# Second attention of a convolution and attention network: projections in thirds between the score tiles, on rounded operands, and three score slots

**Trace summary.** How to read it: one execution, slowest core, us unless ns; L and a number is a source line. 1 busy time by engine, 2 the same in 40 slices (tenths; PEclk the granted TensorE clock), 3 DMA queues, 4 the chain that set the end, 5 groups by cost and what they waited for, 6 DMA issues and landing times.

```text
span 408.4 us, 5562 instructions
## 1 busy us (share of the span) xinstructions
PE 391.0 (96%) x1887; PEld 302.0 (74%) x1892; DVE 311.4 (76%) x699; ACT 279.5 (68%) x530; POOL 116.5 (29%) x113
## 2 busy tenths in 40 slices
PE   8899898999999999999999899999999999998994
PEld 3579895688777888888886688888887766645772
DVE  3798935768888988988899798898899265557745
ACT  1566654558598888888877788888888201457980
POOL 8200004440430730332132063574320000224015
PEclk9999999999999999999999999999999999999999
DMA  7990000000000000000000180000000000000002
GB/s 274 383 312 2 2 2 0 1 2 0 2 1 0 2 0 1 2 1 2 0 0 2 71 343 2 0 0 2 1 1 2 0 2 0 0 2 1 0 2 103
DMA packets 5262, 15.51 MB, mean 38 GB/s; under 512 B 690, under 2 KB 1906, under 8 KB 4978
## 3 DMA queue, kind: packets, MB, share of 16 engines
q1 hardware_dynamic: 4802, 14.19, 9.3%
q10 hardware_dynamic: 432, 0.97, 0.6%
HBM read 14.08 MB, written 1.08 MB: 37 GB/s over the span
## 4 chain that ended last, share of the span: by engine, by line
PE 83%; DVE 7%; ACT 4%; issue 3%; DMA 2%; DVEq 0%; SPq 0%; ACTq 0%
PE ps L1066 13%; PE ps L1068 13%; PE ps L1067 13%; PE ps L1050 13%; PE ps L1162 7%; PE ps L970 2%; PE ps L1002 2%; PE ps L1009 2%; DMA xq<-laid_x_queries 2%; DVE nmax_all L1520 2%; PE ps L827 2%; PE ps L936 2%; PE ps L912 2%; PE ps L959 1%; PE ps L990 1%
## 5 line engine op out<-in xcount | busy, mean ns | idle before, releaser
L706 ACT ACTIVATE exps<-ps,nmax_all 128x1024 bf16<-128x1024 f32 x128 | 142.8, 1115 | 32.5 <-DVE diag_all L1525 32.0
L1520 DVE TENSOR_REDUCE nmax_all<-ps 128x1 f32<-128x1024 f32 x128 | 156.6, 1224 | 7.1 <-PE ps L1068 5.5
L1066 PE MATMUL ps<-qT_hi,kT_hi 128*128 128x512 f32 x256 | 104.7, 409 | 2.2 <-ACT a_rows L723 1.1
L1068 PE MATMUL ps<-qT_hi,kT_lo 128*128 128x512 f32 x256 | 99.8, 390 | 0.0
L1067 PE MATMUL ps<-qT_lo,kT_hi 128*128 128x512 f32 x256 | 99.7, 390 | 0.0
L1066 PEld LDWEIGHTS ps<-qT_hi,kT_hi 128*128 128x128 f32 x256 | 48.1, 188 | 15.6 <-ACT exps L706 1.8
L1050 PE MATMUL ps<-xn,wqkv 128*128 128x342 f32 (+3 forms) x256 | 58.2, 379 | 0.0
L1067 PEld LDWEIGHTS ps<-qT_lo,kT_hi 128*128 128x128 f32 x256 | 48.1, 188 | 10.8 <-issue 0.2
L1068 PEld LDWEIGHTS ps<-qT_hi,kT_lo 128*128 128x128 f32 x256 | 48.0, 188 | 10.3
L487 POOL CAST qT_hi<-xq 128x1024 fp32r<-128x1024 f32 x15 | 15.6, 1040 | 132.5 <-ACT xq L696 132.5
L1050 PEld LDWEIGHTS ps<-xn,wqkv 128*128 128x128 f32 x256 | 42.6, 189 | 11.6 <-issue 1.2
(11 more groups left out here) (216 smaller groups left out, 560.2 us busy)
## 6 DMA issues: line engine op xcount, KB each, us to landing
xs_first<-a_store SPq DMA_DIRECT2D x4, 512.0 KB, 5.4
xs_second<-a_store SPq DMA_DIRECT2D x4, 512.0 KB, 8.3
wqkv<-laid_qkv_weights SPq DMA_DIRECT2D x1, 1536.0 KB, 6.2
wvT<-laid_qkv_weights_T SPq DMA_DIRECT2D x1, 1536.0 KB, 9.5
xq<-laid_x_queries SPq DMA_DIRECT2D x2, 512.0 KB, 6.2
xk<-laid_x_keys SPq DMA_DIRECT2D x2, 512.0 KB, 7.8
x<-in_x SPq DMA_DIRECT2D x1, 1024.0 KB, 12.5
w<-in_L_ffn_W SPq DMA_DIRECT2D x1, 1024.0 KB
```

The lines of the kernel that those rows point to most:

```text
L706: a.activation(exps[:, n % 2, :], slot(job_slot(("score", u, n))), ACT.Exp, bias=nmax_all[:, col:col + 1], accum_out=sum_all[:, col:col + ...
L1066: mm(tgt, keys_hi, qT_hi[:, u % 2, at], start=True, stop=False)
L1068: last = mm(tgt, keys_lo, qT_hi[:, u % 2, at], start=False, stop=True)
L1520: v.tensor_reduce(nmax_all[:, col:col + 1], slot(place), AX_X, ALU.max, negate=True)\
```

**Old kernel.**

| | us |
|---|---|
| median of 3 runs | 410.57 |
| lowest to highest | 410.19 to 412.47 |
| span of the profiled execution | 408.4 |
| PE matmuls busy in it | 391.0 (96%) |
| PE weight loads (beside the matmuls) | 302.0 (74%) |
| DVE busy | 311.4 (76%) |
| ACT busy | 279.5 (68%) |
| POOL busy | 116.5 (29%) |

**Computes.**

```python
def _L1_attn_ref(x, Wqkv, bqkv, W0, b0):
    b, n, d = x.shape
    h = Wqkv.shape[1] // (3 * d)
    qkv = x @ Wqkv + bqkv
    q, k, v = jnp.reshape(qkv, (3, b, n, d, h))
    score = jnp.einsum('bnqh,btqh->bnth', q, k) * d ** (-0.5)
    attn = jax.nn.softmax(score, axis=1)
    av = jnp.einsum('bnnh,bnqh->bnqh', attn, v)
    out = av.reshape(b, n, d * h) @ W0 + b0
    return out
```

**Change tried.**

- Banks 0 to 5 are three score slots; score tile c of the whole run takes slot (2 + c) % 3. Banks 6 and 7 take, in turn, pieces: one third of the next unit's queries ahead of each of tiles 0, 1 and 2, one third of its keys ahead of each of tiles 4, 5 and 6. The extra jobs are pieces too, ahead of tile 3 of units 1, 2 and 9; the two halves of `spread`, and the turned weights and rows, are a piece each. PE waits ahead of a piece for the take-out of the piece two before.
- From unit 2 on, a piece is three fp32r matmuls of 342 columns, on rounded parts and remainders of weights (`wqk_hi`, `wqk_lo`) and tokens (`xqk_hi`, `xqk_lo`). The pieces of unit 1 are one fp32 matmul. Unit 0's projections stay as they were, in slots 0 and 1.
- POOL makes those parts: tokens 0 to 1023 in unit 0, tokens 1024 to 1365 in iteration 2, and 384 weight columns for every unit from 2 on, one unit ahead. It rounds and splits the queries third by third.
- ACT takes a piece ahead of exponential n - 1, where n is the tile that the piece stands ahead of. DVE writes a key piece's remainder ahead of maximum n; the spread is normalised, and the biases are copied, ahead of maximum 3.
- Ahead of the first value matmuls PE no longer waits for exponential 125.
- `xqk_hi` and `xqk_lo` lie where the input image and the convolution's weights lay.

```diff
-        SLOTS = 4
+        SLOTS = 3
+        FIRST_QUERIES, FIRST_KEYS, FIRST_SCORES = 0, 1, 2
...
+        def score_slot(col):
+            return (FIRST_SCORES + col) % SLOTS
...
+        PIECE_BANKS = (6, 7)
+        PIECE_BEFORE = {0: ("query", 0), 1: ("query", 1), 2: ("query", 2), 4: ("key", 0), 5: ("key", 1), 6: ("key", 2)}
+        EXTRA_AT = {"spread": (1, 3), "biases": (2, 3), "turned": (HEADS + 1, 3)}
+        EXTRA_PIECES = {"spread": (("spread", 0, 2), ("spread", 0, 3)), "biases": (("biases", 0, 0),),
+                        "turned": (("turned", 0, 0), ("rows", 0, 0))}
+        def pieces_before(u, n):
+            found = []
+            if n in PIECE_BEFORE and u + 1 < UNITS:
+                kind, r = PIECE_BEFORE[n]
+                found.append((kind, u + 1, r))
+            for kind, at in EXTRA_AT.items():
+                if at == (u, n):
+                    found += EXTRA_PIECES[kind]
+            return found
+        PIECES = [piece for u in range(UNITS) for n in range(TILES) for piece in pieces_before(u, n)]
+        PIECE_AT = {piece: p for p, piece in enumerate(PIECES)}
+        ROUNDED_FROM = 2
...
+        def piece_of(kind, u, r):
+            section = 0 if kind == "query" else 1
+            lo, hi, j, tok = groups(section, u // HEADS)[r]
+            shift = (hi - lo) % 2 if tok else 0
+            place = bank(piece_bank((kind, u, r)), shift, shift + hi - lo)
+            return lo, hi, j, tok - shift, place
+        def queries_split(u):
+            return 3 * u + 1
...
             def queries_remainder(u):
 
-                pool.wait_ge(q_full, 3 * u + 3)
+                for r in range(3):
+                    at = slice(GROUP_AT[r], GROUP_AT[r + 1])
+                    pool.wait_ge(q_full, 3 * u + r + 1)
+                    g.tensor_copy(qT_hi[:, u % 2, at], queries_full[:, at]).then_inc(q_hi, 1)
+                    pool.wait_ge(q_hi, 3 * u + r + 1)
+                    g.tensor_tensor(qT_lo[:, u % 2, at], queries_full[:, at], qT_hi[:, u % 2, at].bitcast(F32),
+                                    ALU.subtract).then_inc(q_split, 1)
+            def split_weights(u):
+                n = u - ROUNDED_FROM + 1
+                if n > 2:
+                    pool.wait_ge(piece_ps, PIECE_AT["key", u - 2, 2] + 1)
+                g.tensor_copy(wqk_hi[:, u % 2, :, :], wqkv[:, u % HEADS, :, :]).then_inc(wqk_rounded, 1)
+                pool.wait_ge(wqk_rounded, n)
+                g.tensor_tensor(wqk_lo[:, u % 2, :, :], wqkv[:, u % HEADS, :, :], wqk_hi[:, u % 2, :, :].bitcast(F32),
+                                ALU.subtract).then_inc(wqk_ready, 1)
+            def split_tokens(n, lo, hi):
+                g.tensor_copy(xqk_hi[:, lo:hi], xn[:, lo:hi]).then_inc(xqk_rounded, 1)
+                pool.wait_ge(xqk_rounded, n)
+                g.tensor_tensor(xqk_lo[:, lo:hi], xn[:, lo:hi], xqk_hi[:, lo:hi].bitcast(F32), ALU.subtract)\
+                    .then_inc(xqk_ready, 1)
+            for u in range(UNITS):
                 if u:
-                    g.tensor_copy(qT_hi[:, u % 2, :], queries_full).then_inc(q_hi, 1)
-                    pool.wait_ge(q_hi, 3 + u)
-                g.tensor_tensor(qT_lo[:, u % 2, :], queries_full, qT_hi[:, u % 2, :].bitcast(F32), ALU.subtract)\
-                    .then_inc(q_split, 1)
-            for u in range(UNITS):
-                queries_remainder(u)
+                    queries_remainder(u)
+                else:
+                    first_queries_remainder()
+                if ROUNDED_FROM <= u + 1 < UNITS:
+                    pool.wait_ge(wqkv_in, 16)
+                    split_weights(u + 1)
...
+                    split_tokens(1, 0, HW)
...
+                    split_tokens(2, HW, KEYS_END)
...
+            def take_queries_piece(u, r):
 
                 b, h = unit(u)
-                act.wait_ge(job_ps, JOB_AT["keys", u, 0] + 1)
-                for lo, hi, j, _ in groups(1, b):
-                    a.activation(kT_hi[:, u % 2, lo:hi], slot(job_slot(("keys", u, 0)), lo, hi), ACT.Identity,
-                                 bias=bqkv[:, j, h:h + 1]).then_inc(k_hi, 1)
-            def evacuate_queries(u):
+                lo, hi, j, _, place = piece_of("query", u, r)
+                act.wait_ge(piece_ps, PIECE_AT["query", u, r] + 1)
+                act.wait_ge(q_split, queries_split(u - 1) if u == 1 else queries_split(u - 2) + r + 1)
+                a.activation(queries_full[:, lo:hi], place, ACT.Identity,
+                             bias=bqkv_q[:, j, h:h + 1], scale=SCORE_SCALE).then_inc(q_full, 1)
...
+                    for kind, of, r in pieces_before(u, n):
+                        if kind == "query":
+                            take_queries_piece(of, r)
+                        elif kind == "key":
+                            take_keys_piece(of, r)
+                        elif kind == "rows":
+                            take_rows(piece_bank(("rows", 0, 0)))
+                        elif kind == "turned":
+                            act.wait_ge(piece_ps, PIECE_AT["turned", 0, 0] + 1)
+                            take_turned(0, piece_bank(("turned", 0, 0)))
+                    if u * TILES + n:
+                        exponential((u * TILES + n - 1) // TILES, (n - 1) % TILES)
+                    if (u, n) == (HEADS, 5):
...
+            def slot_free(col):
+                if col >= SLOTS:
+                    pe.wait_ge(exp_done, col - SLOTS + 1)
+                elif col == 1:
+                    pe.wait_ge(q_full, 3)
+                elif col == 2:
+                    pe.wait_ge(k_split, 3)
...
+            def piece_taken(piece):
+                kind, u, r = piece
+                if kind == "query":
+                    pe.wait_ge(q_full, 3 * u + r + 1)
+                elif kind == "key":
...
+            def project_piece(kind, u, r):
 
                 b, h = unit(u)
-                section = 1 if kind == "keys" else 0
-                slot_free(JOB_AT[kind, u, 0])
-                for at, n, j, tok in segments(section, b):
-                    last = mm(slot(job_slot((kind, u, 0)), at, at + n), wqkv[:, h, j, :], xn[:, tok:tok + n],
-                              start=True, stop=True)
-                last.then_inc(job_ps, 1)
+                lo, hi, j, tok, _ = piece_of(kind, u, r)
+                width = hi - lo + (hi - lo) % 2
+                to = bank(piece_bank((kind, u, r)), 0, width)
+                at = slice(tok, tok + width)
+                if u < ROUNDED_FROM:
+                    last = mm(to, wqkv[:, h, j, :], xn[:, at], start=True, stop=True)
+                else:
+                    pe.wait_ge(wqk_ready, u - ROUNDED_FROM + 1)
+                    pe.wait_ge(xqk_ready, b + 1)
+                    mm(to, wqk_hi[:, u % 2, j, :], xqk_hi[:, at], start=True, stop=False)
+                    mm(to, wqk_hi[:, u % 2, j, :], xqk_lo[:, at], start=False, stop=False)
+                    last = mm(to, wqk_lo[:, u % 2, j, :], xqk_hi[:, at], start=False, stop=True)
+                last.then_inc(piece_ps, 1)
...
+                col = u * TILES + tile
+                slot_free(col)
                 if tile == 0:
-                    pe.wait_ge(k_split, u + 1)
-                    pe.wait_ge(q_split, u + 1)
+                    pe.wait_ge(k_split, 3 * u + 3)
+                    pe.wait_ge(q_split, queries_split(u))
                 rows_ = slice(tile * P, (tile + 1) * P)
                 keys_hi, keys_lo = kT_hi[:, u % 2, rows_], kT_lo[:, u % 2, rows_]
...
-            for g, (kind, u, n) in enumerate(JOBS):
-                if g < 2:
-                    continue
-                if kind == "score":
+            for u in range(UNITS):
+                for n in range(TILES):
+                    for piece in pieces_before(u, n):
+                        if PIECE_AT[piece] >= 2:
+                            piece_taken(PIECES[PIECE_AT[piece] - 2])
+                        kind, of, r = piece
+                        if kind == "spread":
+                            spread_rest(r, piece_bank(piece))
+                        elif kind == "biases":
+                            turn_biases(piece_bank(piece))
+                        elif kind == "turned":
+                            pe.wait_ge(a3_ready, 3)
+                            turn(0, piece_bank(piece), piece_ps)
+                        elif kind == "rows":
+                            turn_rows(piece_bank(piece))
+                        else:
+                            project_piece(kind, of, r)
                     scores(u, n)
...
-            pe.wait_ge(exp_done, UNITS * TILES - 3)
...
+            def keys_remainder(u, r):
 
                 b, h = unit(u)
-                dve.wait_ge(k_hi, 3 * u + 3)
-                for lo, hi, j, _ in groups(1, b):
-                    inst = v.scalar_tensor_tensor(kT_lo[:, u % 2, lo:hi], slot(job_slot(("keys", u, 0)), lo, hi),
```

(73 more changed lines are left out.)

135 lines of the change are left out of this document (62 added, 73 removed).

**Effect.** The kernel now needs 1.7% less time.

The changed kernel takes 403.83 us (median of 4 runs, 402.87 to 405.42) against 410.38 (4 runs, 409.29 to 412.47) for the kernel before: ratio 0.983 (95% interval 0.980 to 0.986), 6.6 us less where 9.9 were forecast.

A forecast was written before the change was run, and what follows sets the result against it. The prediction took TensorE (PE) to bound the second attention's stage. Terms -9.0 (projections), -0.35, -0.3, -0.27 (waits), -1.0 (units 8 and 9) and +1.0 (unit 15) gave -9.9 us, so 400.7 us, range 397.5 to 407.5.

The forecast's parts named there:

- rival 1: Tiles 4 to 6: costlier hand-overs to separate pieces lose 0.3 to 0.45 us a unit, ending at 403 to 408; 17%.
- the largest term: Projections from unit 2 on: rounded pieces save 0.64 us a unit, 9.0 us over 14 units (6.4 to 10.6).
- the plain unit of 13.70: A unit of the second attention without extra jobs should fall from 14.36 to 13.70 us.
- its four places: Start, unit 1, unit 2, and units 8 and 9, said to hold the stage's 4.2 us of waits and seams.
- Units 8 and 9: PE stalls behind DVE's weights and the copy of turned rows fall from 2.7 to 1.7 us: -1.0, bounds 0 and -2.
- Unit 15: Tiles without pieces from (14, 7) on lose time to three slots and DVE's lag: +1.0 us (0.6 to 1.5).
- The waits at the start and in units 1 and 2: Waits that go: -0.35 us at the start, -0.3 in unit 1, -0.27 in unit 2.
- Three slots in plain units at no cost: Plain units: three slots allow 5.0 to 5.5 us a round with pieces against 4.3 needed, so nothing stalls.
- the take-over in tiles 4 to 6 at nothing: PE 1.83, DVE 1.825 and the loop 1.83 us a tile agree within 0.02, so taking out pieces costs nothing.
- rival 4: Three-slot ring runs dry in every unit, exponentials queued behind piece takes: 417 us, slower than before; 8%.
- Rival 2: Pieces don't shorten PE: each of 18 matmuls is paced by its 188 ns weight load, giving 408.5 us; 3%.
- Rival 3: Units 10 to 13: keys' remainders wait for POOL's products, losing 5 to 14 us, giving 410 us; 4%.

The follow-up runs named there:

- Number 1: The changed kernel with its pieces, two banks and three slots, but every piece one fp32 matmul without rounding: 411.3 us, ratio 1.004 to the kernel before.
- Number 7: The changed kernel with DVE's weights of image 0 moved to tiles where GpSimd is mostly quiet, turned in unit 11: 401.57 us, ratio 0.979 to before.
- number 3: The changed kernel with a fourth score slot again in unit 15, from banks 6 and 7: 401.54 us, ratio 0.982 to the kernel before.
- number 5: The changed kernel with its six pieces a unit in three pairs, ahead of tiles 0, 2 and 5: 406.36 us, ratio 0.990 to before.
- number 6: The kernel before, its order and four slots kept, with rounded projections from unit 2 on cut at 512 columns: 407.52 us, ratio 0.994 to before.

**Why the prediction was right, and where it was off.**

- **The number**: 400.7 forecast, 403.83 measured. That is inside the range of 397.5 to 407.5, but just outside my own 398 to 403 and in the 403 to 408 of rival 1. Rival 1's mechanism is not what happened: tiles 4 to 6 last no longer than tiles 0 to 2 (1.39 and a piece of 0.47 each). The largest part of the miss, the slower tiles, stood in no bound, so it is luck that the range had room for it.
- **The mechanism and the largest term** hold: the stage is PE's, a rounded piece costs 0.47 (0.157 a matmul, from the line through the 362- and the 512-column rows), and six take 0.64 us less of PE than the projection did. Number 1 shows that the rest of the change gains nothing on balance.
- **The step that failed** is the plain unit of 13.70. It put 2.82 us of pieces beside eight tiles of 1.36, as if a tile cost the same whatever stood ahead of it. They take (13.90 - 2.82) / 8 = 1.385. That is the term of the sum that was mis-sized: the table misses 0.18 a unit in units 1 to 7 (and 0.08 more in unit 2, for its wait) and 0.15 in 10 to 14, with the same share of units 8 and 9 some 2.4 of the 3.4 us. The trace of before had a hint: in units 7, 8 and 10 to 14 the second tile behind the projection took 1.38 (205.16 to 206.54), the later ones 1.36. I had read the unit where even the second took 1.36. The sum had one too: its four places hold some 3.6 of the 4.2 us of waits and seams, and the rest was put nowhere.
- **Units 8 and 9**, apart from their plain part: -1.0 forecast, -0.2 measured. VectorE's four steps were costed as they lay before, 2.5 us in all. Behind the change GpSimd handles the queries by thirds and so earlier, beside the last step, which takes 1.54 where the same work one tile earlier takes 0.65: 0.9 more lag on the engine that I had named as the one that sets the stalls there. Number 7 wins 2.2 us by moving the steps and the turning; how much of it is GpSimd's share and how much the distance between the steps is not shown.
- **Unit 15**: +1.0 forecast, +1.3 seen, within its bounds. The place and the round of three tiles were right, and number 3 shows the cause; a round is 4.42, not 4.3.
- **The waits at the start and in units 1 and 2**: with the 0.46 of a plain unit taken off, unit 1 fell by 0.30 as forecast and unit 2 by 0.19 where 0.27 were forecast; start and unit 0 fell by 0.48 instead of 0.35.
- **Three slots in plain units at no cost** and **the take-over in tiles 4 to 6 at nothing** (rival 1, rival 4): right. PE has no idle time from 126.10 to 195.61. How near it was, number 5 shows: three tiles without a piece, and the ring runs dry in every unit.
- **Rival 2**, the bound by weight loads, is false for 342 columns and true for 170 (number 6).
- **Rival 3**, VectorE and GpSimd hindering each other, is false where I placed it: the twelve keys' remainders of units 10 to 13 all lie beside GpSimd's products and take 0.57, as elsewhere.

```profile
234.15 2.40 POOL L574 TENSOR_TENSOR xs_first<-xs_first,xv 128x1024 f32<-128x1024 f32 x1
234.87 0.57 DVE L1620 SCALAR_TENSOR_TENSOR kT_lo<-ps,cols,kT_hi 128x342 fp32r<-128x342 f32 x1 [0.33 <-ACT kT_hi L770]
```

It is true for another instruction, the weights' casts and subtractions, which read and write only SBUF. The Trainium skill (SBUF — State Buffer, SBUF: two separate sides) has the two engines share a pair of ports that the one that starts first keeps for its whole instruction, where VectorE has two inputs in SBUF or runs in a mode that uses both ports. 1.02 and 1.11 us in place of 0.34, ending just behind GpSimd's, agree with that, and so do the remainders, with one input in PSUM. The casts have a single input in SBUF, so the half of the rule that the prediction quotes doesn't cover them; in which mode they ran no run here shows. I had used the rule to acquit the remainders and not asked which other instructions it convicts.

**What to carry to other kernels.**

Between two kinds of work on one engine look at the instruction behind the seam as well as at the inserted one: a change that turns one seam into six pays the seam's price six times (0.20 us a unit here), even where nothing waits. When work of one engine is cut up and moved in time, list what of its neighbours reads and writes SBUF alone and will now lie beside it. A ring with one slot fewer costs nothing where the stream has slack, and where it has none the shortfall of every round (0.34 us for three tiles here), so give the slot back in the stretches that don't need what it was traded for.

**What the runs showed of the hardware.**

- A VectorE cast of 128x192 in SBUF takes 0.34 us, 0.92 to 1.11 beside a GpSimd subtraction, and then ends 0.19 to 0.22 behind it; a keys' remainder, with one input in PSUM, keeps its 0.57.
- Rounded matmuls with a weight load each: 0.227 to 0.231 for 512 columns, 0.157 for 342, 0.11 for 170.
- One matmul of 2 columns between two score tiles costs 0.14 us of PE's time, 0.02 its own; behind a piece of any length tried (2, 342 and 512 columns) the matmuls of a tile stand 0.231 apart, not 0.227. The tiles behind the stalls of unit 15 are slow too (298.76 to 300.16, 1.40).
